# An adjacency product with a layer norm in front: identity products ahead of unit 0, splitting from unit 9, and parts of the preparation moved

## The edit

Unit 9 is split too. Unit 0 comes in one load of 1 MB and is loaded ahead of the second group of x, where it came in two halves with the second group of x between; each group of x is loaded one unit later. TensorE multiplies the identity with itself 5 times before the first transposes and 10 times before unit 0. The split of the last group of h stands behind the first two split units on ScalarE, VectorE and GpSimd. In block 0 the wait for the base stands at unit 13 and its sum at unit 14; in the other blocks the wait stays at unit 10 and the sum goes from unit 12 to unit 11. Of the eight statistics of the next group that VectorE puts between the steps of a group's scale, four stand in the first gap, one in each of the next three, and one behind the last step; one stood in each of four gaps and four behind.

```diff
--- before.py
+++ after.py
@@ -34,7 +34,7 @@
 SPLIT = (3, 3)
 TILES_G = TILES_U * len(SPLIT)
 SPLIT_G = sum(SPLIT)
-FIRST = 10
+FIRST = 9
 RING = 8
 EARLY = 4
 X_RING = 4
@@ -54,7 +54,7 @@
     N_ALL = UNITS * N_SPLIT
     assert F == P and UNITS * TILES_U == KT and BLOCKS * BT == KT and UNITS % RING == 0 and UNITS % len(SPLIT) == 0
     assert SPLIT[0] == SPLIT[1] == TILES_U - 1 and N_SPLIT == 3 and TILES_G == 2 * BT
-    assert FIRST % SLOTS == 0 and BLOCKS % 2 == 0 and TILES_G * P == 2 * BM and FIRST >= GROUPS
+    assert BLOCKS % 2 == 0 and TILES_G * P == 2 * BM and FIRST >= GROUPS
 
     def split_units(i, u):
 
@@ -103,7 +103,6 @@
             return lead[:, g % ROWS * 2 + k // BT, k % BT * F:(k % BT + 1) * F].bitcast(F32)
 
         begin_loaded = sem("begin_loaded")
-        begin_adj = sem("begin_adj")
         x_loaded = [sem(f"x_loaded{g}") for g in range(GROUPS)]
         adj_loaded = [sem(f"adj_loaded{j}") for j in range(RING)]
         rows_ready = sem("rows_ready")
@@ -158,17 +157,12 @@
             half = TILES_G // 2
             sp.dma_start(x_sb[:, 0:half, :], x_t[0, :, 0:half * P]).then_inc(begin_loaded, 16)
             sp.dma_start(x_sb[:, half:TILES_G, :], x_t[0, :, half * P:TILES_G * P]).then_inc(x_loaded[0], 16)
-            half = TILES_U // 2
-            sp.dma_start(adj_sb[:, 0, 0:half, :], adj_t[0, 0, :, 0:half, :]).then_inc(begin_adj, 16)
-            load_x(1)
-            sp.dma_start(adj_sb[:, 0, half:TILES_U, :], adj_t[0, 0, :, half:TILES_U, :]).then_inc(adj_loaded[0], 16)
-            load_x(2)
-            for u in range(1, UNITS):
+            for u in range(UNITS):
                 if u >= RING:
                     sp.wait_ge(unit_used, u - RING + 1)
                 load_unit(0, u)
-                if u + 2 < GROUPS:
-                    load_x(u + 2)
+                if u + 1 < GROUPS:
+                    load_x(u + 1)
             load_base(0, 0, 0)
 
             def load_block_unit(i, u, group, half):
@@ -194,15 +188,21 @@
             pool.wait_ge(cleared, 1)
             nc.gpsimd.affine_select(out=identity[:, :], in_=identity[:, :], compare_op=ALU.not_equal, fill=1.0,
                                     base=0, pattern=[[-1, P]], channel_multiplier=1).then_inc(identity_ready, 1)
-            for g in range(GROUPS):
+
+            def scaled_cross_h(g):
+
                 pool.wait_ge(e_ready, g + 1)
                 part = e_sb[:, g * SPLIT_G:(g + 1) * SPLIT_G, :]
                 nc.gpsimd.tensor_scalar(part, part.bitcast(F32), HALF, 1.0, ALU.mult, ALU.mult).then_inc(h_split, 1)
 
+            def base_unit(i):
+
+                return UNITS - 3 if isinstance(i, int) and i == 0 else 10
+
             def trailing_parts(i, u):
 
                 s = u % SLOTS
-                if u == 10:
+                if u == base_unit(i):
                     pool.wait_ge(base_loaded, i * 32 + 32)
                 pool.wait_ge(a1_ready, split_units(i, u) + 1)
                 if not (isinstance(i, int) and i == 0 and u < FIRST + SLOTS):
@@ -212,15 +212,19 @@
 
             def base(i, u):
 
-                if u == 10:
+                if u == base_unit(i):
                     nc.gpsimd.tensor_scalar(base_sb[:, :], base_sb[:, :], ALPHA, 1.0,
                                             ALU.mult, ALU.mult).then_inc(base_scaled, 1)
-                if u == 12:
+                if u == base_unit(i) + 1:
                     pool.wait_ge(base_scaled, i + 1)
                     nc.gpsimd.tensor_tensor(base_sb[:, :], base_sb[:, :], xrow_sb[:, :],
                                             ALU.add).then_inc(base_summed, 1)
 
+            for g in range(GROUPS - 1):
+                scaled_cross_h(g)
             for u in range(FIRST, UNITS):
+                if u == FIRST + SLOTS:
+                    scaled_cross_h(GROUPS - 1)
                 trailing_parts(0, u)
                 base(0, u)
             with pool.Fori(1, BLOCKS) as i:
@@ -286,12 +290,18 @@
                                           start=False, stop=(u == UNITS - 1 and k == N_SPLIT - 1))
                 mm.then_inc(unit_used, 1)
 
+            def warm(count):
+
+                for _ in range(count):
+                    nc.tensor.matmul(small[:, 0:P], identity[:, :], identity[:, :], start=True, stop=True)
+
             pe.wait_ge(identity_ready, 1)
+            warm(5)
             turn(0)
-            pe.wait_ge(begin_adj, 16)
+            warm(10)
+            pe.wait_ge(adj_loaded[0], 16)
             early_products(0, 0, TILES_U // 2)
             turn(1)
-            pe.wait_ge(adj_loaded[0], 16)
             early_products(0, TILES_U // 2)
             turn(2)
             for u in range(1, FIRST):
@@ -356,7 +366,8 @@
                 if g < GROUPS - 1:
                     deviation(g + 2)
                 normalise(g, TILES_G - 2, TILES_G)
-                leading_h(g)
+                if g < GROUPS - 1:
+                    leading_h(g)
 
             def leading_part(i, u):
 
@@ -374,6 +385,10 @@
                                      ACT.Copy, scale=BELOW).then_inc(a1_ready, 1)
 
             for u in range(FIRST, UNITS):
+                if u == FIRST:
+                    act.wait_ge(h_ready, KT)
+                if u == FIRST + SLOTS:
+                    leading_h(GROUPS - 1)
                 leading_part(0, u)
             with act.Fori(1, BLOCKS) as i:
                 for u in range(UNITS):
@@ -416,30 +431,30 @@
                 dve.wait_ge(std_ready, n + 1)
                 nc.vector.reciprocal(rough[:, k0:k1], std[:, k0:k1]).then_inc(ln_step, 1)
                 if ahead:
-                    statistics(g + 1, 0)
+                    for k in range(BT):
+                        statistics(g + 1, k)
                 dve.wait_ge(ln_step, n * STEPS + 3)
                 nc.vector.tensor_tensor(square[:, k0:k1], rough[:, k0:k1], rough[:, k0:k1],
                                         ALU.mult).then_inc(ln_step, 1)
                 if ahead:
-                    statistics(g + 1, 1)
+                    statistics(g + 1, BT)
                 dve.wait_ge(ln_step, n * STEPS + 4)
                 nc.vector.scalar_tensor_tensor(error[:, k0:k1], square[:, k0:k1], -0.5, var[:, k0:k1],
                                                ALU.mult, ALU.mult).then_inc(ln_step, 1)
                 if ahead:
-                    statistics(g + 1, 2)
+                    statistics(g + 1, BT + 1)
                 dve.wait_ge(ln_step, n * STEPS + 5)
                 if g >= 2:
                     dve.wait_ge(h_ready, (g - 1) * TILES_G)
                 nc.vector.scalar_tensor_tensor(rstd[:, g % 2, k0:k1], error[:, k0:k1], 1.5, rough[:, k0:k1],
                                                ALU.add, ALU.mult).then_inc(rstd_ready, 1)
                 if ahead:
-                    statistics(g + 1, 3)
+                    statistics(g + 1, BT + 2)
                 dve.wait_ge(rstd_ready, n + 1)
                 nc.vector.scalar_tensor_tensor(shift[:, g % 2, k0:k1], mean2[:, k0:k1], -0.5,
                                                rstd[:, g % 2, k0:k1], ALU.mult, ALU.mult).then_inc(scale_ready, 1)
                 if ahead:
-                    for k in range(BT, TILES_G):
-                        statistics(g + 1, k)
+                    statistics(g + 1, BT + 3)
 
             def h_part(g):
 
@@ -482,9 +497,6 @@
                 if g < GROUPS - 1:
                     variance(g + 2)
                 cross_h(g - 1)
-            trailing_h(GROUPS - 1)
-            cross_h(GROUPS - 1)
-
             def add_large(i):
                 dve.wait_ge(base_summed, i)
                 dve.wait_ge(d_used, split_units(i, 0))
@@ -514,6 +526,9 @@
                                         ALU.subtract).then_inc(a2_dve, 1)
 
             for u in range(FIRST, UNITS):
+                if u == FIRST + SLOTS:
+                    trailing_h(GROUPS - 1)
+                    cross_h(GROUPS - 1)
                 trailing_parts(0, u)
             with dve.Fori(1, BLOCKS) as i:
                 for u in range(UNITS):
```

## The program it belongs to

```python
def _layernorm(x, axis=-1, eps=1e-05):
    m = jnp.mean(x, axis=axis, keepdims=True)
    v = jnp.var(x, axis=axis, keepdims=True)
    return (x - m) / jnp.sqrt(v + eps)

def reference(x, adj, L0_gnn_h):        # x, h: 8192 x 128, adj: 8192 x 8192, float32
    h = jnp.maximum(_layernorm(x, axis=-1), 0.0)
    x = x + (1.0 - 0.1) * (adj @ h) + 0.1 * L0_gnn_h
    return x
```

## The kernel as it stood

| what | value |
| --- | --- |
| median of 3 runs | 790.98 us (790.52 to 792.38) |
| the profiled execution | 789.93 us, span 787.9 us |
| PE, ACT, DVE, POOL busy | 98%, 93%, 81%, 80% of the span |
| DMA | 93.9% of 16 engines, mean 362 GB/s; 415 to 426 GB/s in each 5 us from 10 to 50 us |
| `d_sb` (L509), mean of one | 1756 ns on DVE |
| trailing part (L210), mean of one | 2408 ns on POOL, of which it waited 3.60 us for the load of `xrow_sb` before the first |
| statistics (L391) | three in 0.67 us on DVE |
| PE idle before L268 / L285 in the whole span | 2.1 / 3.6 us |
| granted TensorE clock | 0.998 over the span; 0.50 from 62 to 64 us, 1.00 from 66 us on |

### Profiler output for the unedited kernel

The page is one execution under the profiler, slowest core; times in us unless marked ns, Lnnn a source line. Parts: engine busy times, 40 slices in busy tenths (PEclk is TensorE's granted clock), DMA queues, the critical chain, the costliest instruction groups (busy, mean ns, idle before and its releaser), DMA issues.

```text
span 787.9 us, 10599 instructions
## 1 busy us (share of the span) xinstructions
PE 772.0 (98%) x2850; PEld 532.7 (68%) x2850; DVE 636.6 (81%) x703; ACT 728.9 (93%) x574; POOL 628.0 (80%) x292
## 2 busy tenths in 40 slices
PE   6979999999999999999999999999999999999998
PEld 3536776776676676676677677667667667667665
DVE  5986878788788878878887887878878887887885
ACT  3788999999999999999999999999999999999995
POOL 0128888888988889898888888889898888888886
PEclk9999999999999999999999999999999999999999
DMA  8998999999999999999999999999999999999990
GB/s 323 420 418 305 349 397 363 383 363 371 386 345 405 359 374 373 358 396 351 398 359 365 391 345 397 364 381 368 362 392 352 389 365 368 380 349 408 351 349 13
DMA packets 45224, 285.32 MB, mean 362 GB/s; under 512 B 5024, under 2 KB 5024, under 8 KB 12576
## 3 DMA queue, kind: packets, MB, share of 16 engines
q1 hardware_dynamic: 45216, 285.23, 93.9%
HBM read 281.02 MB, written 4.19 MB: 362 GB/s over the span
## 4 chain that ended last, share of the span: by engine, by line
PE 97%; DMA 2%; POOL 0%; SPq 0%; DVE 0%; issue 0%; DVEq 0%
PE large L261 27%; PE large L268 22%; PE small L285 22%; PE small L276 22%; PE large L253 4%; DMA xrow_sb<-x_t 1%; DMA adj_sb<-adj_t 1%; PE lead L241 1%; POOL a_sb L210 0%; DVE out_sb L498 0%; SPq L151 0%; SPq L160 0%; SPq L159 0%; SPq L148 0%; DVEq L497 0%
## 5 line engine op out<-in xcount | busy, mean ns | idle before, releaser
L210 POOL TENSOR_TENSOR a_sb<-adj_sb,a_sb 128x1024 fp32r<-128x1024 f32 x246 | 591.5, 2408 | 106.1 <-ACT a_sb L373 101.2
L509 DVE SCALAR_TENSOR_TENSOR d_sb<-lead,adj_sb 128x1536 fp32r<-128x1536 f32 x246 | 431.9, 1756 | 120.8 <-ACT lead L368 118.9
L373 ACT ACTIVATE a_sb<-adj_sb 128x1536 fp32r<-128x1536 f32 x246 | 366.1, 1488 | 32.3 <-PE small L276 2.2
L368 ACT ACTIVATE lead<-adj_sb 128x1536 fp32r<-128x1536 f32 x246 | 353.2, 1436 | 0.0
L268 PE MATMUL large<-d_sb,e_sb 128*128 128x512 f32 x738 | 312.7, 532 | 2.1 <-DVE d_sb L509 2.1
L261 PE MATMUL large<-adj_sb,plain_h 128*128 128x512 f32 x492 | 251.1, 591 | 0.0
L268 PEld LDWEIGHTS large<-d_sb,e_sb 128*128 128x128 f32 x738 | 139.0, 188 | 133.0 <-issue 118.1
L285 PE MATMUL small<-a_sb,h_sb 128*128 128x512 f32 x738 | 210.2, 393 | 3.6 <-POOL a_sb L210 3.6
L276 PE MATMUL small<-a_sb,h_sb 128*128 128x512 f32 x738 | 210.3, 393 | 0.0
L513 DVE TENSOR_TENSOR a_sb<-adj_sb,lead 128x512 fp32r<-128x512 f32 x246 | 166.5, 677 | 1.4 <-PE small L285 1.4
L285 PEld LDWEIGHTS small<-a_sb,h_sb 128*128 128x128 f32 x738 | 138.7, 188 | 36.2 <-issue 4.0
(11 more groups left out here) (27 smaller groups left out, 86.7 us busy)
## 6 DMA issues: line engine op xcount, KB each, us to landing
adj_sb<-adj_t SPq DMA_DIRECT2D x255, 1024.0 KB, 5.2
base_sb<-h_t SPq DMA_DIRECT2D x16, 256.0 KB, 5.7
xrow_sb<-x_t SPq DMA_DIRECT2D x16, 256.0 KB, 5.8
out_t<-out_sb SPq DMA_DIRECT2D x16, 256.0 KB, 5.6
x_sb<-x_t SPq DMA_DIRECT2D x7, 512.0 KB, 10.4
adj_sb<-adj_t SPq DMA_DIRECT2D x2, 512.0 KB, 8.0
x_sb<-x_t SPq DMA_DIRECT2D x2, 256.0 KB, 2.8
```

The costliest lines, as they stand in the source:

```text
L210: nc.gpsimd.tensor_tensor(a2_sb[:, s, 1:N_SPLIT, :], adj_sb[:, u % RING, 1:N_SPLIT, :], a1_sb[:, s, 1:N_SPLIT, :].bitcast(F32), ALU.subtra ...
L368: nc.scalar.activation(lead[:, s * N_SPLIT:(s + 1) * N_SPLIT, :], adj_sb[:, u % RING, 0:N_SPLIT, :], ACT.Copy, scale=BELOW).then_inc(lead_ ...
L373: nc.scalar.activation(a1_sb[:, s, :, :], adj_sb[:, u % RING, 0:N_SPLIT, :], ACT.Copy, scale=BELOW).then_inc(a1_ready, 1)
L509: nc.vector.scalar_tensor_tensor(d_sb[:, s, :, :], a1, 1.0 + 1.0 / HALF, a[:, 0:N_SPLIT, :], ALU.mult, ALU.subtract).then_inc(d_ready, 1)
```

## Forecast, written ahead of the run

TensorE was taken to bound the kernel, with slack only in the first 65 us. Turn 2.9 us plus start 1.0 minus statistics 0.4 gave 3.5 us saved, so 787.5 us, range 785.4 to 790.0.

## On the chip

The edit saved 0.75% of the run time.

The kernel after takes 785.29 us (784.74 to 785.73) where the kernel before took 791.23 us (790.07 to 792.38): the ratio is 0.9925, with a 95% interval of 0.9912 to 0.9938, so 5.9 us less. The two profiled executions took 785.73 and 789.93 us, 4.2 us apart; the one of before was 1.3 us under its median, the one of after 0.4 us above its.

The account below looks back on a forecast made before the run.

Parts of the forecast that it names:

- the sign of the statistics: VectorE's preparation: a group's scale comes three statistics (0.67 us) later, VectorE's total stays unchanged; entered as 0.4 us lost.
- Afterwards GpSimd does not wait for that load: Turn to split units: GpSimd's first trailing part no longer waits for the base load; before, TensorE idled 3.65 us for it.
- this turn at 50.5 us: ScalarE turns to unit 9, now split, at about 50.5 us, where it now splits the last group of h.
- waits over 4 us for d, longer than before: Unit 9 at the turn: TensorE waits over 4 us for d, against 2.08 us before, but ends unit 9 at 56.5.
- unit 11 ends 2.9 us earlier at full clock: End of the turn: unit 11 ends near 62.8 us; 2.9 us saved, or 1.6 if units 9 and 10 run at half clock.
- 1.0 us saved: Start: unit 0's first products and the transposes together save 1.0 us, with the clock raised by identity products.
- The moved base sum of the later blocks: Later blocks: the moved base sum falls into GpSimd's slack and changes nothing.

## Afterwards

### Why the prediction was wrong: the sign of the statistics

The forecast was 787.5 us, in a range of 785.4 to 790.0; the kernel took 785.29 us, a gain of 5.9 us instead of 3.5. The direction and the largest cause were right. The step that failed is the statistics: they were entered as a loss of 0.4 us, and their new order gained 2.1 us.

The main cause of the measured gain is that block 0's base load no longer gates GpSimd's early trailing parts. With that wait alone put back, the kernel took 790.71 us, 0.9997 of before: then all else is hidden behind the load. Two causes then decide how much of the freed time is taken: the new order of the statistics (put back alone: 787.39 us, so 2.1 us) and the identity products (taken out alone: 786.11 us, so 0.8 us). These do not add up to the gain, since the base wait hides the others: the new order of the statistics alone in the kernel before changed nothing (791.51 us, 1.0007 of before). What the moved wait would gain alone, without the other parts, was not measured.

Point by point:

- "Afterwards GpSimd does not wait for that load", the load of the base: right, and the largest part.
- "A group's scale comes three statistics (0.67 us) later; VectorE's total is unchanged. I take 0.4 us lost": this is the step that failed. It counted operations, and these are indeed the same, but VectorE's total was not: from one group to the next it took 5.02 us before and 4.43 us after. One operation, the square of the reciprocal with 8 columns, took 0.73 to 0.78 us from the third group on, because GpSimd was scaling `e_sb` at the time (0.83 us). With GpSimd's scaling cut to 8 columns and the old order kept, the square took 0.15 us and a group 4.42 us. The four statistics read PSUM and fit under the scaling (0.84 us beside 0.83), so the new order gives back 0.6 us in each of five groups. In the kernel before, the new order alone let ScalarE turn to the split units 2.4 us earlier. The forecast put this turn at 50.5 us, which is 49.9 us with its own 1.0 us won at the start and 0.4 us lost by the statistics; it came at 47.21 us, 2.7 us earlier.
- TensorE "waits over 4 us for d, longer than before", but unit 11 ends 2.9 us earlier at full clock: the wait was 1.98 us; with the statistics in their old order it was 4.27 us, near the forecast. The way from ScalarE's turn to the end of unit 11 was counted as 12.3 us (50.5 to 62.8) and took 14.2 us (47.21 to 61.44), which took back 1.9 of the 2.7 us. Two things were seen there. The clock fell to 0.50 from 52 to 54 us, in unit 9. And the postponed split of the last group took VectorE 1.4 us longer beside GpSimd (2.36 us instead of 0.96) and held up unit 11. With identity products in the gap the clock stayed at 1.00 and the kernel took 785.49 us; with the split put back alone it took 784.98 us: neither alone changes the time. With both, the way from unit 9's plain product to unit 12 took 12.60 us instead of 13.77 in one profile, so they account for about 1.2 us of the 1.9; the median, 784.43 us, does not stand clear of the spread, and the rest is open.
- "1.0 us saved" at the start: unit 1 began 0.9 us earlier in the profile, and without the identity products the kernel took 0.8 us more. TensorE waited 1.09 us for the load of unit 0, so this load bounded the gain, as forecast. That the identity products act by raising the clock is not shown: the first two products of unit 0 took 1.98 us instead of 3.78, but the granted clock reads 1.00 there in both kernels.
- The moved base sum of the later blocks: nothing, as forecast; the spans differ by what is won before 62 us.
- The terms were read from one execution of before, of 789.93 us, 1.3 us under the median of the comparison. The net of the 2.7 and 1.9 us above, 0.8 us, this 1.3 us, and 0.4 us by which the profiled execution of after lies above its median make up the 2.4 us that were missing, but for rounding. So it is partly luck that the forecast came as close as it did: two errors of about 2 us and more stood against each other.

Nor did the forecast see that splitting unit 9 is a loss. With the split from unit 10 on, and nothing else undone, the kernel took 781.96 us, 3.3 us less than the kernel after (2.9 us by the ratios to before); with the last group's split back in its old place as well, 780.74 us. The unsplit products of unit 9 take 3.44 us on TensorE, about the time in which ScalarE and VectorE make the first split unit's d (47.21 to 50.46 us). Split, unit 9 leaves TensorE idle for 1.98 us and waiting behind that.

### What to carry to other kernels

Before moving work between engines, look for an operation whose time is far too long for its size, and look at what the neighbouring engine runs in the same moment: here a square of 8 columns took 0.73 us instead of 0.15, on a VectorE that was counted as busy for 4.93 us of every 5 us. Changing the order of operations gave 2.1 us here without removing any. Undo the parts of a bundled change one at a time, and read each against the wait that gates the rest: here one part hid the others, and one, the earlier split, cost about half as much as the change won. At the turn from one stage to the next, the bottleneck engine did better here with work that was ready, even though it costs more (3.44 us for an unsplit unit against 2.95), until the others had made their first results: 781.96 us against 785.29.

### What the runs showed of the hardware that was not expected

- A VectorE multiplication of 128x8 with both inputs in SBUF took 0.73 to 0.78 us beside a GpSimd scaling of 128x768 in SBUF (0.83 us), and 0.15 to 0.17 us beside one of 8 columns (0.20 us). A `scalar_tensor_tensor` of 128x768 with two SBUF inputs took 2.36 us instead of 0.95 beside a GpSimd `tensor_tensor` of 128x1024; that it was held by it is read from the times, and no run took that instruction away.
- VectorE's `d_sb`, which reads one input from PSUM and one from SBUF, took 1756 ns on average before and after, beside a GpSimd that is 80% busy, and 1.76 us once with GpSimd idle.
- 1.98 us of TensorE idle time at the turn was followed by half clock (0.50 from 52 to 54 us) in the kernel after, and by full clock (1.00) in the kernel without the identity products. With the wait for the base put back, 1.97 us were followed by full clock too. So whether a gap of this length costs the clock can't be read from its length alone.
- The kernels whose turn waits for the base load spread by 2.8 to 4.9 us over their executions (788.76 to 791.55, 788.59 to 793.45 us), the kernel after by 1.0 us (784.74 to 785.73 us). That the landing of the load makes this spread is suggested by the three profiles with the wait, not shown for every execution.
